# A decoder layer's second norm moved into its first stage, and the third norm's rows split in SBUF and transposed by DMA

### What is the reference?

```python
# x [4, 1024, 512], ctx [4, 64, 512], all float32
x = x + mixer(layernorm(x), ...)               # in_proj, grouped conv, gate, norm, MLP, out_proj
x = x + cross_attention(layernorm(x), ctx, mask, Wq, bq, Wk, bk, Wv, bv, Wo, bo)   # 8 heads, 64 keys
x = x + experts(layernorm(x), Wg, We, be)      # top 1 of 8, capacity 512 rows each, one shared We
```

### What was edited?

The second norm leaves the second stage. In the first stage, while tile t is worked on, the rows of tile t-1 are normalised, split and transposed by DMA into the buffer mT, stored in DRAM (x2t), and the second stage loads them as x2T, one load per four subtiles. The last tile's rows are done in the second stage by the same helpers. The third norm's rows are split into high and low parts in SBUF (x3hl) and transposed by two DMAs per subtile; router and expert product come at j-8 and the output at j-9. The rows of x are loaded later than before, since two uses of a buffer now lie between. The row additions of bo wait for loads only.

```diff
@@ a_sp: while tile t is worked on
+                if not first:
+                    sp.wait_ge(x1_done, SUBS * t)
+                    sp.sem_inc(sp_go, 1)
+                    sp.dma_start(x1_dram[t - 1], xs[:, 1 - half, :, :]).then_inc(x1_stored, 16)
+                    for s in range(2):
+                        transpose_x(sp, 2 * t, s, mT)
+                    sp.wait_ge(x1_stored, 16 * t)
+                    sp.sem_inc(sp_go, 1)
+                    sp.wait_ge(xn_done, SUBS * (2 * t) + SUBS)
+                    sp.sem_inc(sp_go, 1)
+                    sp.dma_start(xs[:, 1 - half, :, :], rows).then_inc(x_landed[1 - half], 16)
+                    for s in range(2, SUBS):
+                        transpose_x(sp, 2 * t, s, mT)
+                    xt_all(sp, 2 * t)
+                    sp.sem_inc(sp_go, 1)
+                    sp.dma_start(x2t_dram[t - 1], mT[:, :, :, :]).then_inc(x2t_stored, 16)
...
@@ a_act, in the loop over g
+                    if g < SUBS and not first:
+                        normalise_x(act, 2 * t, xs[:, 1 - half], g)
...
@@ a_dve
-                    if 2 <= g < 2 + SUBS:
-                        ln_stats(dve, t + 1, 1 - half, g - 2, b + half)
-                    if g == 2 + SUBS:
-                        ln_var(dve, t + 1)
...
+                    if g > GROUPS - SUBS and not last:
+                        if g == GROUPS - SUBS + 1:
+                            dve.wait_ge(x_landed[1 - half], 16 * (b + half + 1))
+                        ln_stats(dve, xs[:, 1 - half], g - GROUPS + SUBS - 1)
+                if not last:
+                    ln_var(dve, 2 * t + 1)
...
                 for s in range(SUBS):
                     x1_part(t, half, s)
+                    if not last:
+                        dve.wait_ge(x1_done, SUBS * t + s + 1)
+                        ln_stats(dve, xs[:, half], s)
+                if not last:
+                    ln_var(dve, 2 * t + 2)
@@ a_pool
+                if not first:
+                    ln_factors(pool, 2 * t)
+                    xt_lo_part(pool, 2 * t, 0)
...
+                    if g + 1 < SUBS and not first:
+                        xt_lo_part(pool, 2 * t, g + 1)
@@ the second stage
-        LN2_AT, T2_AT, S_AT, PV_AT, WE_AT, Y_AT = 2, 3, 4, 6, 7, 8
+        BIAS_AT, S_AT, PV_AT, X3_AT, WE_AT, Y_AT = 3, 4, 6, 7, 8, 9
@@ b_sp
+                if real(z) and z + RING < NSUB:
+                    sp.wait_ge(out_stored[z % RING], 16 * (z // RING + 1))
+                    nx = z + RING
+                    sp.dma_start(xr[:, z % RING, :], x1_dram[nx // SUBS, :, nx % SUBS, :])\
+                      .then_inc(x1_landed[z % RING], 16)
+                if real(w):
+                    sp.wait_ge(x3_lo, w + 1)
+                    at_least(sp, we_done, w - 1)
+                    for q in range(2):
+                        sp.dma_start(x3T[:, w % 2, q, :, :], x3hl[:, w % 2, q, :], transpose=True)\
+                          .then_inc(x3_landed[w % 2], 16)
@@ b_pe
-                if fresh(t):
-                    pe.wait_ge(xn2_done, t - AHEAD + 1)
-                    at_least(pe, t2_lo, t - AHEAD)
-                    transpose4(T2_B, xn2[:, (k - T2_AT) % 2, :], t2_tr)
...
-                if real(w):
-                    pe.wait_ge(xn3_done, w + 1)
-                    at_least(pe, t3_lo, w)
-                    transpose4(T3_B, xn3[:, (k - WE_AT) % 2, :], t3_tr)
...
-                    pe.wait_ge(t3_lo, w + 1)
+                    pe.wait_ge(x3_landed[w % 2], 32 * (w // 2 + 1))
@@ b_act, in normalise
+                act.wait_ge(xn3_done, n + 1)
+                act.activation(x3hl[:, q, 0, :], xn3[:, q, :], ACT.Copy).then_inc(x3_hi, 1)
@@ b_dve
+                if real(v):
+                    dve.wait_ge(x3_hi, v + 1)
+                    dve.tensor_tensor(x3hl[:, v % 2, 1, :], xn3[:, v % 2, :], x3hl[:, v % 2, 0, :], ALU.subtract)\
+                       .then_inc(x3_lo, 1)
-                if fresh(t):
-                    lo_part(t - AHEAD, t2_hi, x2T[:, (k - T2_AT) % 2], T2_B, t2_lo)
-                if real(w):
-                    lo_part(w, t3_hi, x3T[:, (k - WE_AT) % 2], T3_B, t3_lo)
```

More of the change, by code:

```diff
@@ L162, in bass_decoder_kernel @@
         out_done, x1_done, x1_stored = sem("out_done"), sem("x1_done"), sem("x1_stored")
+        x2t_stored = sem("x2t_stored")
+        x2t_landed = [sem(f"x2t_landed{n}") for n in range(2)]
         OUT_BANK = [6, 7, 2, 3]
@@ L168, in bass_decoder_kernel @@
         XT_PER_TILE = 16 * 2 * SUBS // 2
-        def transpose_x(sp, t, s):
-            if s == 0:
[L174 to L191, removed]
+        def rows_of(t):
+            return max(2 * t - 1, 0) if isinstance(t, int) else 2 * t - 1
+        def transpose_x(sp, n, s, dst):
+            sp.wait_ge(xl_done, SUBS * n + s + 1)
+            sp.sem_inc(sp_go, 1)
+            for q in range(2):
+                sp.dma_start(dst[:, q, :, s * P:(s + 1) * P], xhl[:, s % 2, q, :], transpose=True)\
+                  .then_inc(xt_landed[s % 2], 16)
@@ L192, in normalise_x, with xt_all @@
+        def xt_all(eng, n):
+            for q in range(2):
+                eng.wait_ge(xt_landed[q], XT_PER_TILE * n + XT_PER_TILE)
+        def normalise_x(act, n, rows, s):
+            if s == 0:
+                act.wait_ge(nb_done, n + 1)
+            at_least(act, xl_done, SUBS * n + s - 1)
+            at_least(act, xt_landed[s % 2], XT_PER_TILE * n + 32 * (s // 2))
+            act.activation(xf[:, s % 2, :], rows[:, s, :], ACT.Identity, bias=nb[:, s:s + 1],
                            scale=rs[:, s:s + 1]).then_inc(xn_done, 1)
-            act.wait_ge(xn_done, SUBS * t + s + 1)
+            act.wait_ge(xn_done, SUBS * n + s + 1)
@@ L194, in normalise_x, with xt_lo_part @@
             act.activation(xhl[:, s % 2, 0, :], xf[:, s % 2, :], ACT.Copy).then_inc(xh_done, 1)
-        def xt_lo_part(pool, t, s):
-            pool.wait_ge(xh_done, SUBS * t + s + 1)
+        def xt_lo_part(pool, n, s):
+            pool.wait_ge(xh_done, SUBS * n + s + 1)
             pool.tensor_tensor(xhl[:, s % 2, 1, :], xf[:, s % 2, :], xhl[:, s % 2, 0, :], ALU.subtract)\
                 .then_inc(xl_done, 1)
[L201 to L204, removed]
@@ L206, in ln_var, with ln_stats @@
-        def ln_var(dve, t):
-            carry(dve, pad_dve[:, :], (bn_done, SUBS * t + SUBS), (xn_done, SUBS * t))
+        def ln_stats(dve, rows, s):
+            dve.bn_stats(bn[:, s, :], rows[:, s, :]).then_inc(bn_done, 1)
+        def ln_var(dve, n):
+            carry(dve, pad_dve[:, :], (bn_done, SUBS * n + SUBS), (xn_done, SUBS * n))
             for s in range(SUBS):
@@ L335, in prep_sp @@
             for s in range(2):
-                transpose_x(sp, 0, s)
+                transpose_x(sp, 0, s, xT)
             sp.wait_ge(p_whi, FC_N)
@@ L451, in prep_act @@
                 split(FC_PIECE + k)
-            normalise_x(act, 0, 0, 0)
-            normalise_x(act, 0, 0, 1)
+            normalise_x(act, 0, xs[:, 0], 0)
+            normalise_x(act, 0, xs[:, 0], 1)
             act.activation(cb16[:, 0, :], cproj_bv, ACT.Copy, scale=W_SCALE).then_inc(p_cb, 1)
@@ L461, in prep_act @@
                 split(CPROJ_PIECE + n)
-            normalise_x(act, 0, 0, 2)
-            normalise_x(act, 0, 0, 3)
+            normalise_x(act, 0, xs[:, 0], 2)
+            normalise_x(act, 0, xs[:, 0], 3)
             for q in range(CONV_N):
@@ L488, in prep_dve @@
             dve.memset(ones1[:, :], 1.0).then_inc(p_vec, 1)
+            dve.wait_ge(x_landed[0], 16)
             for s in range(SUBS):
-                ln_stats(dve, 0, 0, s, 0)
+                ln_stats(dve, xs[:, 0], s)
             ln_var(dve, 0)
@@ L597, in a_sp, with tile @@
         def a_sp(sp):
-            def tile(b, half, rows):
+            def tile(b, half, rows, first=False):
                 t = HALVES * b + half
-                for s in range(SUBS):
[L601 to L606, removed]
@@ L608, in a_sp @@
-            for half in range(HALVES):
-                tile(0, half, x_v[1, half])
-            with sp.Fori(1, B - 1) as b:
-                for half in range(HALVES):
-                    tile(b, half, x_v[b + 1, half])
-            tile(B - 1, 0, x1_dram[0])
+                if not first:
[12 more added lines that the diff above has]
+                    xt_all(sp, 2 * t)
+                    sp.sem_inc(sp_go, 1)
+                    sp.dma_start(x2t_dram[t - 1], mT[:, :, :, :]).then_inc(x2t_stored, 16)
@@ new lines, in tile, with next_rows @@
+                sp.wait_ge(ipg, GROUPS * t + GROUPS)
+                sp.sem_inc(sp_go, 1)
+            def next_rows(t):
+                for s in range(SUBS):
+                    transpose_x(sp, 2 * t + 1, s, xT)
+            tile(0, 0, None, first=True)
+            next_rows(0)
+            tile(0, 1, x_v[1, 0])
+            next_rows(1)
+            with sp.Fori(1, B - 1) as b:
+                tile(b, 0, x_v[b, 1])
+                next_rows(HALVES * b)
```

(153 more changed lines are left out.)

42 lines of the change are left out of this document (12 added, 30 removed).

### What does the profiler show before the change?

The page is one execution under the profiler, slowest core; times in us unless marked ns, Lnnn a source line. Parts: engine busy times, 40 slices in busy tenths (PEclk is TensorE's granted clock), DMA queues, the critical chain, the costliest instruction groups (busy, mean ns, idle before and its releaser), DMA issues. The chain is left out here.

```text
span 1318.2 us, 20433 instructions
## 1 busy us (share of the span) xinstructions
PE 1279.0 (97%) x7084; PEld 665.0 (50%) x7084; DVE 810.4 (61%) x1980; ACT 571.0 (43%) x1408; POOL 519.6 (39%) x529
## 2 busy tenths in 40 slices
PE   5999999999999999999999999999996999999997
PEld 2455455445545545554554554455453555555553
DVE  5766358427436743733763474285685888888875
ACT  5543234314324422431432343144395666666662
POOL 1324304403421430431243044034205777777764
PEclk9999999999999999999999999999998999999999
DMA  9700110110011011011001101102210111111111
GB/s 329 249 1 1 32 64 1 32 65 1 12 27 58 2 32 66 1 25 68 6 1 32 65 1 32 65 1 78 62 54 9 47 51 59 56 57 57 51 39 41
DMA packets 62742, 63.63 MB, mean 48 GB/s; under 512 B 42544, under 2 KB 43312, under 8 KB 60592
## 3 DMA queue, kind: packets, MB, share of 16 engines
q1 hardware_dynamic: 61776, 62.24, 15.3%
q10 hardware_dynamic: 864, 0.08, 0.0%
HBM read 36.09 MB, written 16.78 MB: 40 GB/s over the span
## 5 line engine op out<-in xcount | busy, mean ns | idle before, releaser
L70 PE MATMUL bank<-xT,in_w 128*128 128x512 f16 x512 | 194.8, 380 | 2.2 <-issue 2.1
L72 PE MATMUL bank<-xT,in_w 128*128 128x512 f16 x512 | 194.7, 380 | 0.0
L71 PE MATMUL bank<-xT,in_w 128*128 128x512 f16 x512 | 194.6, 380 | 0.0
L1072 POOL TENSOR_TENSOR hsum<-hh 128x512 f32<-128x512 f32 x8 | 10.2, 1272 | 316.2 <-DVE hh L943 316.2
L1072 POOL TENSOR_TENSOR hsum<-hsum,hh 128x512 f32<-128x512 f32 x48 | 61.1, 1272 | 175.0 <-DVE hh L943 175.0
L815 ACT ACTIVATE work<-bank 128x512 f16<-128x512 f32 x64 | 37.3, 582 | 170.3 <-PE bank L72 170.3
L837 ACT ACTIVATE hT<-hh 128x512 f16<-128x512 f32 x64 | 40.3, 630 | 140.8 <-DVE hh L943 140.8
L947 DVE SCALAR_TENSOR_TENSOR hT<-hh,hT 128x512 f16<-128x512 f32 x64 | 73.9, 1154 | 44.5 <-ACT hT L837 44.5
L70 PE MATMUL bank<-hT,conv_fc_w 128*128 128x512 f16 x256 | 97.0, 379 | 0.0
L71 PE MATMUL bank<-hT,conv_fc_w 128*128 128x512 f16 x256 | 97.0, 379 | 0.0
L72 PE MATMUL bank<-hT,conv_fc_w 128*128 128x512 f16 x256 | 97.0, 379 | 0.0
(11 more groups left out here) (255 smaller groups left out, 3259.5 us busy)
## 6 DMA issues: line engine op xcount, KB each, us to landing
xs<-in_x_dram SPq DMA_DIRECT2D x8, 1024.0 KB, 5.3
x_scratch<-xs SPq DMA_DIRECT2D x8, 1024.0 KB, 3.9
out_dram<-xs SPq DMA_DIRECT2D x32, 256.0 KB, 2.0
xs<-x_scratch SPq DMA_DIRECT2D x24, 256.0 KB, 3.0
stage<-in_fc_wT_dram SPq DMA_DIRECT2D x2, 1024.0 KB, 9.4
raw<-in_out_wT_dram SPq DMA_DIRECT2D x2, 1024.0 KB, 13.6
raw<-in_cproj_w_dram SPq DMA_DIRECT2D x2, 1024.0 KB, 14.5
stage<-in_in_wT_dram SPq DMA_DIRECT2D x2, 1024.0 KB, 6.9
```

The source lines that it names most:

```text
L70: pe.matmul(out, l_hi, r_hi, start=start and n == 0, stop=False)
L71: pe.matmul(out, l_hi, r_lo, start=False, stop=False)
L72: mm = pe.matmul(out, l_lo, r_hi, start=False, stop=stop and n == last)
L1072: pool.tensor_tensor(hsum[:, :], first_h, hh[:, g % 2, :], ALU.add)\
```

### How fast was the old version?

| | before |
|---|---|
| median of 3 runs, us | 1319.16 |
| the profiled execution's own time, us | 1320.04 |
| its span, us | 1318.2 |
| mean granted TensorE clock, share of full speed | 0.991 |
| TensorE busy, us (share of span) | 1279.0 (97%) |
| VectorE busy | 810.4 (61%) |
| ScalarE busy | 571.0 (43%) |
| GpSimd busy | 519.6 (39%) |
| DMA transposes (xT<-xn), issues | 72 |

### Did it help?

The edit cost 1.1% of the run time.

The change made the kernel slower: 1332.72 us (median of 4 runs, 1331.49 to 1334.94) against 1318.74 us (4 runs), a ratio of 1.0107 with a 95% interval of 1.0089 to 1.0124.

A forecast was written before the change was run, and what follows sets the result against it. The prediction took TensorE, busy 99.94 of 100 us in the second stage, as the bound: 60 transpose groups x 0.44 = 26.4 us off 1319.2 gives 1292.8 us. It predicted 1293 us, 8 in 10 between 1285 and 1304.

The forecast's parts named there:

- what leaves TensorE: TensorE: 28 transpose groups of the second norm and 32 of the third leave, 0.44 us each, 26.4 us in all.
- the 8.7 forecast: Second stage: a full step of 9.61 us becomes about 8.7 us.
- the added work of the first stage is free: First stage: the norm adds some 5 us each to ScalarE, GpSimd and VectorE per 110 us tile, half their time free.
- what is added lies beside the path: Both stages: added norm work and 2.5 us DMA transposes do not lengthen TensorE's path; GpSimd, near 84%, is not yet limiting.
- VectorE loses work: Second stage: VectorE loses the second norm's statistics and splits; no net time given.
- I put that at zero: Kernel end: last row's chain grows about 2 us, but one expert product no longer stands ahead; net zero.
- transposed rows that come late: Transfer queue delivers late; TensorE waits 1.3 us in each of 32 steps, 41.6 us, giving 1334 us; slower overall 0.07.

### Why was the prediction wrong?

The forecast was 1293 us (1285 to 1304), the time 1332.7 us.

**Right: what leaves TensorE.** 60 groups of four transposes at 0.44 us were taken from it, 26.4 us by the forecast. With the ScalarE copy moved and the split done on GpSimd, the steps were 8.56 us, close to the 8.7 forecast; with the second norm's part alone they were 9.00 us, one group of 0.44 us more.

**Nearly right: the added work of the first stage is free.** TensorE stays busy 95 of 95 us in a window there, and the first maximum of the second stage comes 0.8 us later (0.8 to 3.6 us in the profiles of the changed kernel and its four variants). With the second norm's part alone the kernel took 1306.5 us, 12.3 us less than before. That this equals 28 groups at 0.44 us is partly chance: in its profile the 31 steps of the second stage took 14.9 us less, the end 1.4 us less, and the start 3.5 us more.

**Wrong, and decisive: "what is added lies beside the path", argued from busy shares.** VectorE at 84 of 100 us and ScalarE at 64 were read as room, and TensorE at 99.94 as what alone sets the time. But the work of the others forms a ring: VectorE's variance, GpSimd's factors, ScalarE's normalisation and high part of prT (the attention's weights, transposed), VectorE's low part of prT and the rest of its step up to the next variance. An engine inside a ring idles while the others have their turn, so its share can be low while the ring has no slack. In the trace before, that ring took 2.42 + 7.10 = 9.52 us, the same as TensorE's step, and this could be read there: in the full steps, VectorE idled 1.0 to 1.2 us in front of the low part of prT, released by ScalarE and not by TensorE, and in a full step followed from variance to variance (1155.31 to 1164.83 us) no operation on the ring waited for TensorE. TensorE's own work was 9.44 us of these 9.5 to 9.6, as the runs showed. To gain from a shorter TensorE step, the ring had to shrink as well. The change took 2.27 us off VectorE's leg (statistics 1.07, two splits out of PSUM at 0.60) and put two new pieces in: a copy of 0.63 us on ScalarE ahead of prT's high part, and a split on VectorE that mostly took 1.8 us. The ring became 3.08 + 6.76 = 9.84 us.

**The main cause is the VectorE split colliding with GpSimd, on a ring that the ScalarE copy had lengthened.** The split takes 0.68 us alone and up to 1.81 us when GpSimd runs a 512-element operation on SBUF beside it; with 0.68 the step was 8.72 us, with 1.80 it was 9.84. 18 of the 32 splits were slow, together 19 us over 0.68 each. Moved behind the maximum, where GpSimd mostly waits, the split took 0.68 us and full steps 8.72 to 8.87 us (1319.0 us in all); the four splits that met a GpSimd addition at that place too took 1.78 to 1.79 us. Moved 0.63 us out of the ring, the ScalarE copy alone brought the steps to 8.62 us and the time to 1303.3 us, 29.4 us less, with every instruction and transfer kept. Either move brings the full steps near TensorE's own 8.56 us; the copy's gains more, since it takes 0.67 us off one leg and, by a shorter collision (most splits 1.25 us), 0.4 to 0.6 us off the other.

This is what the Trainium skill states in "SBUF — State Buffer", in the sections on the two sides of SBUF and on who interferes with whom: a VectorE instruction with two SBUF inputs and a GpSimd instruction that reads SBUF share a port pair, and the second one waits for the first to finish. The trace agrees: the split beside an addition that ended at 1165.27 ended 0.54 us later. The splits that it replaced read one input from PSUM and took 0.68 us beside the same GpSimd addition, as in the trace before:

```profile
1152.32 0.68 DVE L1423 SCALAR_TENSOR_TENSOR x3T<-bank,x3T 128x512 f16<-128x512 f32 x1
```
```profile
1151.82 1.27 POOL L1369 TENSOR_TENSOR xs<-xs,bo_row 128x512 f32<-128x512 f32 x1 [0.95 <-ACT xn L1297]
```

The forecast gave the new split and the new copy no price of their own: it wrote only that VectorE loses work.

**Missed: the last tile's rows.** Four steps carry their statistics, normalisation and split, and took 10.34 to 10.49 us: some 7 us over 8.6. It is the same ring: two more operations of ScalarE (0.80 and 0.63 us) stand ahead of prT's high part, and that leg took 4.70 us. GpSimd was busy 8.3 us of these steps, not full. With the copy moved they took 9.7 to 9.9 us, with the split on GpSimd as well 10.1 to 10.3. The forecast counted ordinary steps only.

**Wrong, smaller: the end, "I put that at zero".** From the last maximum to the end it is 39.7 us against 33.9. Two expert products instead of one follow the last values, and the router of each waits for the count of the row before it. Behind waits of 2 us, TensorE's granted clock also fell for a while from 2.4 to 1.2 GHz, and matmuls took 0.63 us instead of 0.38 (the granted clock of 1290 to 1335 us is 0.87 on average):

```profile
1315.63 0.17 PE L70 MATMUL bank<-wg_w,x3T 128*128 128x8 f16 x1 [2.21 <-DVE kv L1505]
...
1317.59 0.63 PE L70 MATMUL bank<-we_w,x3T 128*128 128x512 f16 x1
```

The kernel before has such matmuls at its end too, 8 of them (0.91 on average in the same window) against 17. Each starts its successor 0.21 us later, so by estimate the clock makes some 2 of the 5.8 us. With the copy moved there were 7, and the end still took 36.6 us, 2.7 more than before: that much is the order of the work.

**The sum.** The 31 steps were forecast at 291.3 - 26.4 = 264.9 us and took 296.0, 31 us more: 19 from slow splits, about 7 from the last tile's rows, the rest from the ramp and a ring of 8.72 us. The end adds 5.8 us. The danger that the forecast named, transposed rows that come late, did not occur: no wait of TensorE ended with them. That its figure for this case, 1334 us, is so near the measured time is chance.

### What carries over to other kernels?

Before work is taken off a full engine, measure the next ring: follow one buffer or one engine's order from an operation to the same operation of the next step, and add the legs. Legs taken from start to start add up to the step by themselves, so count what of them is work and what is waiting for an engine outside the ring. If the work is near the step time, the gain is capped there, whatever the busy shares say, and each operation added to it, even by position in an engine's queue alone, is paid in every step. A VectorE operation that changes from a PSUM input to two SBUF inputs should be placed where GpSimd is idle, or priced as its own time plus what is left of a GpSimd operation.

### What did the runs show of the hardware?

- The same VectorE subtraction (128x512, two SBUF inputs) took 0.68 us beside an idle GpSimd and 1.80 to 1.81 us behind a GpSimd addition of 1.27 us. It works both ways: with the copy moved, GpSimd's addition of bo took 1.72 us while a split was still running:

```profile
1158.30 1.36 DVE L1492 TENSOR_TENSOR x3hl<-xn,x3hl 128x512 f16<-128x512 f32 x1
```
```profile
1157.85 1.27 POOL L1415 TENSOR_TENSOR bias<-stage,maskb 128x512 f32<-128x512 f32 x1
1159.08 1.72 POOL L1427 TENSOR_TENSOR xs<-xs,bo_row 128x512 f32<-128x512 f32 x1
```

- The extra transfers cost the compute engines nothing that shows: with 124 GB/s instead of 57 between 1100 and 1200 us, matmuls still took 0.38 us and VectorE's reads of PSUM 0.68 us.
- A fixed order can lock into a bad phase: the slow split repeated in 18 of 32 steps although GpSimd idles 2.46 us in the same step.
- A busy share of 99.94 of 100 us did not mean that TensorE alone set the time: waits of 0.08 to 0.17 us per step lay under the drain that counts as busy.
